# Two alternating feature-major row buffers in a state-space and feed-forward kernel: out projection inside FFN-up, LayerNorm 1 in FFN-down, DMA transposes from group 2 on

## What was changed

XT, BT and XT1 (a region of HID) go. Two buffers FM0 and FM1 take their place: group g keeps xn, then Y, then x2, then z all in FM[g % 2]. The out projection of group g+1 and its LayerNorm 2 move to the middle of FFN-up of group g, after 12 of its 24 weight pairs, and the steps of LayerNorm 2, the DMA transposes of x2 and the addition of the mixer output are spread between the hidden products of its second half. LayerNorm 1 of group g+2 moves to FFN-down of group g, with its DMA transposes and token-wise delta. DMA transposes and the token-wise delta now begin with group 2 instead of group 5 (x2 goes by DMA from group 1 on); only the first two groups use TensorE for transposes of xn and for delta. The mean row that the token-wise delta needs is made in MLP-down of group 0 instead of group 3.

```diff
@@ -27,8 +27,7 @@
 INV_D = 1.0 / 1024.0
 
 
-
-NPE = 5
+FO = 12
 
 
 LAST = NG - 1
@@ -60,8 +59,9 @@
             stage("G", g + 1)
         stage("M2", g)
         stage("S", g + 1)
-        stage("F", g)
+        out.extend(("F", g, j) for j in range(FO))
         stage("O", g + 1)
+        out.extend(("F", g, j) for j in range(FO, NPAIR["F"]))
         stage("FD", g)
     return out
...
@@ -128,13 +128,11 @@
         GG = GTGG[:, 4096:8192]
         HA = GTGG[:, 4096:8192]
         ZA = GTGG[:, :].bitcast(F32)
-        XT = sb("XT", 4096, BF16)
-        Y = XT
-        BT = sb("BT", 4096, BF16)
+
+        FM = [sb("FM0", 4096, BF16), sb("FM1", 4096, BF16)]
         HID = sb("HID", KH * G, BF16)
         HB = HID[:, KF * G:KH * G]
         ZA0 = HID[:, 0:8192].bitcast(F32)
-        XT1 = HID[:, 8192:12288]
         SW = [X[2][:, 0:PAIR], X[2][:, PAIR:2 * PAIR], HID[:, 0:4096].bitcast(F32), HID[:, 4096:8192].bitcast(F32)]
         RING = [sb(f"W{i}", PAIR, BF16) for i in range(NS)]
...
 
-                if g < NPE:
-                    t.wait_ge(a_xT, 4 * g + 4)
-                else:
-                    t.wait_ge(d_xT, 64 * (g - NPE + 1))
-                gate_groups(g, range(16), XT, bank_wait)
+                t.wait_ge(d_xT, 64 * (g - 1))
+                gate_groups(g, range(16), FM[g % 2], bank_wait)
...
@@ -435,23 +428,21 @@
                         else:
                             t.wait_ge(v_p0, 2)
                     else:
-                        li = last_on_bank(48, i)
+                        li = last_on_bank(2 * FO, i)
                         t.wait_ge((a_fg, v_h)[li % 2], 24 * (g - 1) + li // 2 + 1)
                     for k in range(KD):
                         c0 = 1024 * (k % 2) + 512 * h
-                        ins = t.matmul(ps[i % 8][:, :], Y[:, k * G + tau * P:k * G + (tau + 1) * P],
+                        ins = t.matmul(ps[i % 8][:, :], FM[g % 2][:, k * G + tau * P:k * G + (tau + 1) * P],
                                        ws[k // 2][:, c0:c0 + 512], start=(k == 0), stop=(k == KD - 1))
                     ins.then_inc(p_o, 1)
 
             def mlp1(g):
-                if g < NPE:
-                    t.wait_ge(a_x2T, 4 * g + 4)
+                if g == 0:
+                    t.wait_ge(a_x2T, 4)
                 else:
-                    t.wait_ge(d_x2T, 64 * (g - NPE + 1))
+                    t.wait_ge(d_x2T, 64 * g)
                 for i in range(KH):
-                    if 0 < g < NPE - 1 and 24 <= i < 28:
-                        t.wait_ge(a_xT, 4 * (g + 1) + i - 24 + 1)
-                    elif i >= 8:
+                    if i >= 8:
                         t.wait_ge(a_m1, 32 * g + i - 7)
                     elif g == 0:
                         t.wait_ge(a_g, 16 + last_on_bank(16, i) + 1)
@@ -459,10 +450,7 @@
                         t.wait_ge(v_fd, 8 * (g - 1) + last_on_bank(8, i) + 1)
                     if i % 2 == 0:
                         w = pair("M1", g, i // 2)
-                    fm_group(i % 8, w, 1024 * (i % 2), BT, p_m1)
-                    if 0 < g < NPE - 1 and i == 23:
-                        t.wait_ge(a_m1, 32 * g + 20)
-                        transposes(HA, (0, 1, 2, 3), v_xh, 4 * (g + 1), p_xT)
+                    fm_group(i % 8, w, 1024 * (i % 2), FM[g % 2], p_m1)
 
             def tm_half(name, g, h, n_pairs, done, used, bank_wait, hid_wait, tps=(0, 1)):
 
                    for jj in tm_half("M2", g, h, 8, p_m2, p_m2w, bank_wait, hid_wait):
-                        if 0 < g < NPE - 1 and h == 0 and jj == 0:
-                            t.wait_ge(a_g, 16 * (g + 1) + 16)
-                            delta(g + 1, XT)
-                            if g == NPE - 2:
-                                mean_row()
+                        if g == 0 and h == 0 and jj == 1:
+                            t.wait_ge(a_m1, KH)
+                            mean_row()
...
-            def ffn_up(g):
+                        fm_group(i % 8, w, 1024 * (i % 2), FM[LAST % 2], p_f)
+
+            def ffn_up(g, pairs):
                 t.wait_ge(d_zT, 64 * g + 64)
-                for m in range(KF):
+                for m in pairs:
                     w = pair("F", g, m)
                     for i in (2 * m, 2 * m + 1):
-                        if i >= 8:
+                        if 2 * FO <= i < 2 * FO + 8:
+                            t.wait_ge(v_o, 8 * (g + 1) + i - 2 * FO + 1)
+                        elif i >= 8:
                             t.wait_ge((a_fg, v_h)[i % 2], 24 * g + m - 3)
                         else:
                             li = last_on_bank(16, i)
                             t.wait_ge((v_bm, v_u)[li % 2], 8 * (g + 1) + li // 2 + 1)
-                        fm_group(i % 8, w, 1024 * (i % 2), BT, p_f)
+                        fm_group(i % 8, w, 1024 * (i % 2), FM[g % 2], p_f)
 
             def ffn_down(g):
                 def bank_wait(i):
-                    if g + 1 < NG:
-                        t.wait_ge(v_o, 8 * (g + 1) + last_on_bank(8, i) + 1)
-                    else:
-                        li = last_on_bank(48 + 2 * NHALF, i)
-                        t.wait_ge((a_fg, v_h)[li % 2], 24 * g + li // 2 + 1)
+                    li = last_on_bank(48 + (2 * NHALF if g == LAST else 0), i)
+                    t.wait_ge((a_fg, v_h)[li % 2], 24 * g + li // 2 + 1)
 
 ...
@@ -584,9 +567,7 @@
                                 pass
                         return
                     for jj in tm_half("FD", g, h, 6, p_fd, p_fdw, bank_wait, hid_wait):
-                        if g + 1 < NPE and h == 1 and jj == 3:
-                            t.wait_ge(v_fd, 8 * g + 4)
-                            transposes(HB, (0, 1, 2, 3), v_x2h, 4 * (g + 1), p_x2T)
+                        pass
 
             t.wait_ge(v_id, 1)
...
@@ -608,8 +589,9 @@
                 mlp2(g)
                 if g + 1 < NG:
                     state(g + 1)
-                    ffn_up(g)
+                    ffn_up(g, range(FO))
                     out_proj(g + 1)
+                    ffn_up(g, range(FO, KF))
                 else:
                     last_ffn_up()
...
@@ -678,30 +660,30 @@
                     ac.wait_ge(v_sc, 8 * g + c + 1)
                     if c == 0:
                         ac.wait_ge(v_v1, g + 1)
-                    ac.activation(Y[:, c * G:(c + 1) * G], HS[c % 2][:, :], AF.Identity).then_inc(a_y, 1)
+                    ac.activation(FM[g % 2][:, c * G:(c + 1) * G], HS[c % 2][:, :], AF.Identity).then_inc(a_y, 1)
                     ac.activation(HC[:, c:c + 1], HS[c % 2][:, G - 1:G], AF.Identity).then_inc(a_hc, 1)
 
-            def evict_x2T(g, taus):
+            def evict_first_x2T(taus):
                 for tau in taus:
-                    ac.wait_ge(p_x2T, 4 * g + tau + 1)
-                    ac.activation(BT3[:, :, tau * P:(tau + 1) * P],
+                    ac.wait_ge(p_x2T, tau + 1)
+                    ac.activation(FM3[0][:, :, tau * P:(tau + 1) * P],
                                   pt[tau].rearrange("p (k t) -> p k t", k=KD), AF.Identity).then_inc(a_x2T, 1)
 
             def transpose_xn(g):
+                ac.wait_ge(p_f, 48 * (g - 1))
                 for tau in range(NT):
                     ac.wait_ge(v_xh, 4 * g + tau + 1)
-                    ac.dma_start_transpose(XT3[:, :, tau * P:(tau + 1) * P],
+                    ac.dma_start_transpose(FM3[g % 2][:, :, tau * P:(tau + 1) * P],
                                            HA[:, tau * D:(tau + 1) * D]).then_inc(d_xT, 16)
 
-            def transpose_x2(g):
-                for tau in range(NT):
-                    ac.wait_ge(v_x2h, 4 * g + tau + 1)
-                    ac.dma_start_transpose(BT3[:, :, tau * P:(tau + 1) * P],
-                                           HB[:, tau * D:(tau + 1) * D]).then_inc(d_x2T, 16)
+            def transpose_x2(g, tau):
+                ac.wait_ge(v_x2h, 4 * g + tau + 1)
+                ac.dma_start_transpose(FM3[g % 2][:, :, tau * P:(tau + 1) * P],
+                                       HB[:, tau * D:(tau + 1) * D]).then_inc(d_x2T, 16)
 
             def transpose_z(g, tau):
                 ac.wait_ge(a_z, 4 * g + tau + 1)
-                ac.dma_start_transpose(BT3[:, :, tau * P:(tau + 1) * P],
+                ac.dma_start_transpose(FM3[g % 2][:, :, tau * P:(tau + 1) * P],
                                        HB[:, tau * D:(tau + 1) * D]).then_inc(d_zT, 16)
 
...
@@ -729,16 +711,11 @@
                 for m in range(KH):
                     if g == 0 and m == 0:
                         ac.wait_ge(v_xz, 4)
-                    if g == 0 and m == 16:
-                        ac.wait_ge(v_v1, 2)
-                        ac.wait_ge(p_dl, 2)
                     ac.wait_ge(p_m1, 32 * g + m + 1)
                     ac.activation(HID[:, m * G:(m + 1) * G], ps[m % 8][:, :], AF.Gelu,
                                   bias=CBM1[:, m:m + 1]).then_inc(a_m1, 1)
-                    if 0 < g < NPE - 1 and m == 23:
```

(175 more changed lines are left out.)

1 line of the change is left out of this document (removed).

## What the kernel has to compute

```python
def block(x):                       # x: 32 x 2048 x 1024, f32
    xn = layernorm(x) * n1w + n1b
    gate, gg = split(silu(xn @ gate_w + gate_b))         # 1024 -> 2 x 1024
    u  = (xn * gate) @ state_w + state_b                 # 1024 -> 1024
    Bm = gg @ state_w + state_b
    delta = softplus(mean(xn @ state_w + state_b, -1))   # one number per token
    y = scan(h = exp(-delta) * h + delta * Bm * u)       # along the tokens
    x = x + y @ out_w + out_b
    x2 = layernorm(x) * n2w + n2b
    return x + gelu(x2 @ mlp_w1 + b1) @ mlp_w2 + b2      # 1024 -> 4096 -> 1024

def ffn(z):                         # int32 weights, scaled by 1/127
    return (silu(z @ wg.T) * (z @ wu.T)) @ wd.T          # 1024 -> 3072 -> 1024

x = x + block(layernorm(x))
x = x + ffn(layernorm(x))
```

## Where the time went without the edit

| | |
|---|---|
| three runs | 4947.55, 5582.99, 5926.78 us |
| profiled execution, its own time | 4952.94 us |
| span of the profiled execution (slowest core) | 4951.4 us |
| spans of the eight cores | 4940.7 to 4951.4 us |
| mean granted TensorE clock of the cores | 0.999 to 1.000 |
| TensorE busy | 4902.2 us (99%), 23056 matmuls |
| VectorE busy | 1863.7 us (38%) |
| ScalarE busy | 1067.1 us (22%) |
| chain that ended last | PE 96%, DMA 2% |
| HBM | read 874.08 MB, written 77.64 MB |

### One profiled run, no edit

The page is one execution under the profiler, slowest core; times in us unless marked ns, Lnnn a source line. Parts: engine busy times, 40 slices in busy tenths (PEclk is TensorE's granted clock), DMA queues, the critical chain, the costliest instruction groups (busy, mean ns, idle before and its releaser), DMA issues.

```text
span 4951.4 us, 63717 instructions; the slowest of 8 cores (4940.7 to 4951.4 us)
## 1 busy us (share of the span) xinstructions
PE 4902.2 (99%) x23056; PEld 2242.7 (45%) x23056; DVE 1863.7 (38%) x3018; ACT 1067.1 (22%) x1658; POOL 125.4 (3%) x241
## 2 busy tenths in 40 slices
PE   6999999999999999999999999999999999999999
PEld 3444444444444444444444444444444444444445
DVE  6244341443424434143451434424244242443411
ACT  3222213222122211222112121121211212112121
POOL 0111110000000000000000000000000000000000
PEclk9999999999999999999999999999999999999999
DMA  9989999988775766848657586775756757576553
GB/s 242 185 144 189 166 167 231 182 217 211 201 197 147 193 158 161 200 132 216 148 176 181 147 200 153 179 177 142 190 159 179 175 146 190 167 186 148 161 165 124
DMA packets 383261, 870.45 MB, mean 176 GB/s; under 512 B 191984, under 2 KB 192112, under 8 KB 378736
## 3 DMA queue, kind: packets, MB, share of 16 engines
q1 hardware_dynamic: 179520, 697.48, 49.6%
q0 software_dynamic: 34128, 124.27, 16.1%
q10 hardware_dynamic: 169312, 44.63, 6.7%
HBM read 874.08 MB, written 77.64 MB: 192 GB/s over the span
## 4 chain that ended last, share of the span: by engine, by line
PE 96%; DMA 2%; ACTq 1%; issue 0%; DVE 0%; SPq 0%; ACT 0%; POOL 0%; DVEq 0%; POOLq 0%
PE ps L322 60%; PE ps L480 30%; PE ps L442 4%; DMA W<-s_G 1%; DMA W<-w_G 1%; PE ps L527 1%; DMA BT<-HID 0%; DMA s_G<-W 0%; ACTq L699 0%; PE ps L333 0%; ACTq L704 0%; DMA X<-x_in 0%; SPq L273 0%; POOL W L310 0%; DVE BN L830 0%
## 5 line engine op out<-in xcount | busy, mean ns | idle before, releaser
L322 PE MATMUL ps<-BT,W 128*128 128x512 bf16 x10112 | 2190.6, 379 | 6.7 <-DMA BT<-HID 5.8
L480 PE MATMUL ps<-W,HID 128*128 128x512 bf16 x7168 | 1553.6, 379 | 0.0
L322 PEld LDWEIGHTS ps<-BT,W 128*128 128x128 bf16 x10112 | 989.5, 98 | 1201.8 <-issue 11.7
L480 PEld LDWEIGHTS ps<-W,HID 128*128 128x128 bf16 x7168 | 701.1, 98 | 844.3
L1043 DVE SCALAR_TENSOR_TENSOR HID<-ps,FS 128x512 bf16<-128x512 f32 x360 | 247.7, 691 | 796.0 <-PE ps L322 756.1
L322 PE MATMUL ps<-GTGG,W 128*128 128x512 bf16 x2048 | 447.0, 380 | 6.4 <-DVE TMP L928 3.3
L736 ACT ACTIVATE HID<-ps,CBM 128x512 bf16<-128x512 f32 x512 | 343.5, 688 | 491.4 <-PE ps L322 475.6
L322 PE MATMUL ps<-XT,W 128*128 128x512 bf16 x1920 | 418.6, 380 | 1.4 <-ACT XT L623 1.4
L757 ACT ACTIVATE FS<-ps 128x512 f32<-128x512 f32 x360 | 212.9, 597 | 914.5 <-PE ps L322 914.2
L988 DVE TENSOR_TENSOR X<-X,ps 128x512 f32<-128x512 f32 x120 | 77.1, 684 | 720.8 <-PE ps L480 720.8
L322 PEld LDWEIGHTS ps<-GTGG,W 128*128 128x128 bf16 x2048 | 200.6, 98 | 249.8 <-issue 10.1
(11 more groups left out here) (103 smaller groups left out, 1654.9 us busy)
## 6 DMA issues: line engine op xcount, KB each, us to landing
W<-s_M SPq DMA_DIRECT2D x407, 512.0 KB, 5.2
W<-s_F SPq DMA_DIRECT2D x304, 512.0 KB, 3.7
W<-s_FD SPq DMA_DIRECT2D x152, 512.0 KB, 3.8
W<-s_G SPq DMA_DIRECT2D x120, 512.0 KB, 6.1
W<-w_M POOLq DMA_DIRECT2D x105, 512.0 KB, 14.6
W<-w_F POOLq DMA_DIRECT2D x80, 512.0 KB, 7.2
W<-s_S SPq DMA_DIRECT2D x60, 512.0 KB, 13.1
W<-s_O SPq DMA_DIRECT2D x60, 512.0 KB, 3.9
```

The lines of the kernel that those rows point to most:

```text
L322: ins = t.matmul(ps[bank][:, :], w[:, c0 + k * P:c0 + (k + 1) * P], rhs[:, k * G:(k + 1) * G], start=(k == 0), stop=(k == KD - 1))
L480: ins = t.matmul(ps[i % 8][:, :], HID[:, k * G + tau * P:k * G + (tau + 1) * P], w[:, 512 * kk:512 * (kk + 1)], start=(k == 0), stop=(k == ...
```

## Expected

TensorE was taken to bound the kernel, busy 4902.2 of 4951.4 us. From the fastest run's 4947.55 us, about 20 us less for removed work and waits, plus 2 us for DMA transposes, gave 4930 us, range 4916 to 4960.

## Timing with the edit

The kernel now needs 3.3% more time.

| | kernel before | changed kernel |
|---|---|---|
| undisturbed executions | 4947.55 to 4952.42 us | 5092.95 to 5145.47 us |
| ratio of these executions | | 1.0333, 95% interval 1.0258 to 1.0408 |

The change makes the kernel 3.3% slower. In half of the executions of either kernel, the profiled one of the changed kernel (5187.02 us) among them, one die ran at a lower granted clock and took longer, so the times compared in this document are those of the other, undisturbed executions. Its span was 5079.1 us against 4942.7 us for core 0 of the kernel before.

A forecast was written before the change was run, and what follows sets the result against it.

The forecast's parts named there:

- The prediction's saving of 19.4 us: On TensorE: seven sets of transposes removed, 13.7 us, and 24 delta matmuls of groups 2 to 4, 5.7 us.
- What was taken off TensorE: Seven transpose sets (13.7 us), 24 delta matmuls (5.7 us) and short waits beside them (1 us): about 20 us off.
- Moving removes no work, and VectorE has the room: Moving out projection and LayerNorms saves nothing itself; VectorE can fit LayerNorm 2 between FFN-up's hidden products, which wait 796.0 us.
- the 796.0 us that the prediction gave: The time VectorE's hidden products were said to wait for TensorE, taken as room for LayerNorm 2.
- Seven more sets of DMA transposes under a DMA share of up to 0.94: 2 us: Added DMA transposes must land before MLP-up and the gates while DMA is loaded; this was put at 2 us lost.
- The counter-case it named, 4985 us: Full DMA queues in the first four groups delay transposes or weights at seven places by 8 us each, or VectorE delays.
- Its other half: The counter-case's alternative: VectorE holds back banks in FFN-up by 3 us in each of 15 groups, also giving 4985 us.

## Afterwards

### Why the prediction was wrong

It gave 4930 us (4916 to 4960, 95% within 2%); the changed kernel took 5092.95 us and more, 3.3% longer than before.

**The main cause.** From group 2 on, ScalarE hands over the DMA transposes of the rows of LayerNorm 1 (xn), from group 1 on those of LayerNorm 2 (x2), and it exchanges delta, one number for each token, through DRAM, while the weights are still being cast in, which goes on to about 1500 us. In that time one hand-over took up to 29.4 us on core 0 instead of 1.3, and the 4 KB store of delta up to 78.0 us to land (on core 3). The PSUM evictions stand behind these instructions in ScalarE's program and started only after them, so TensorE filled its eight banks and stopped, for 32.5 us in the longest case on core 0. The casts are not needed for it: with the early transposes back on TensorE, one transpose of group 5 took 22.7 us to issue while loads of bf16 weights held 64.3% of the DMA engines and no cast ran. That the early transposes and the exchange of delta cost the time, and nothing else in the change does, was tested from both sides: the new order and buffers without them took 4949.85 to 4955.44 us (before: 4948.79 to 4958.24), the old order with them 5110.38 to 5114.78 us, a ratio of 1.0326 where the whole change had 1.0333. The path to TensorE differs: in the old order the transposed x2 itself came late (69.6 us of waits on the slowest core), since its transposes took up to 30.4 us to issue and up to 56.5 us to land, and the evictions were behind 47.1 us. No run moved these issues to the queue of another engine, and none had the early transposes without the early exchange of delta.

**The sum on core 0.** It took 136.4 us longer (5079.1 less 4942.7). The prediction's saving of 19.4 us has to be added: 155.8 us were lost. New waits behind ScalarE's evictions make 95.8 us (51.8 + 26.8 + 17.2; on cores 0 to 3 95.8 to 128.4), waits for weights 30.9 us (18.6 + 5.5 + 4.2 + 2.6). The rest, 29 us, fits matmuls at a lower clock. From 150 to 1650 us, where the mean granted clock was 0.96, core 0 loaded 6227 weights, one for each matmul; at the pace of the late windows, 1390 in 300 us, they need an estimated 1344 us, and the stretch less its 131.3 us of waits is 1368.7 us, so about 25 us more. The windows of core 0 behind the 32.5 us wait show one case:

```profile
480.00:500.00 20.00, 18.36 (x72) 7.76 (x74) 0.00 (x0) 10.76 (x17) 0.53 (x1) 0.82 1.31 80
500.00:520.00 20.00, 19.89 (x92) 9.08 (x93) 0.00 (x0) 8.25 (x12) 0.33 (x1) 1.00 0.89 171
```

TensorE had stood still from 449 to 481.6 us, and the granted clock fell to 0.50 in that pause. It was still 0.50, 1.2 instead of 2.4 GHz, in the first 5 us of work, to 486.6 us, and 1.00 from 487.6 us on. In the first window 18.36 us of work held 74 weight loads, that is 248 ns for a matmul in the mean, and in the second it was 19.89 / 93 = 214 ns. That is 2.5 us for this pause.

**What was taken off TensorE: right.** 248 matmuls fewer, as counted, and no longer wait at the start. What they save was not measured by itself.

**"Moving removes no work, and VectorE has the room": right.** With the order alone changed, no wait of TensorE after the start was over 4.5 us. (The hidden products' waits for TensorE were 756.1 us; the 796.0 us that the prediction gave is their idle time for all reasons.)

**"Seven more sets of DMA transposes under a DMA share of up to 0.94: 2 us": this step failed, and with it the exchange of delta, which had no term of its own.** The step asked whether the transposed data and the weights would be there in time. The weights cost 30.9 us on core 0, though with xn back on TensorE and x2 still by DMA the slowest core had no wait for them. The transposed data was in time: it landed up to 64.9 us after the issue on core 0, and TensorE waited for it 0.8 us at most on any core. The step did not ask what the issuing engine does in the meantime. It took the issue as free, and the page does not count it as busy. ScalarE's queue in the kernel before already showed z's transposes taking up to 4.3 us to issue in the first groups, where 1.3 was usual (core 0; duration in ns, min/median/max):

```profile
L704 ACTq DMA_TRANSPOSE BT<-HID x16: 1249/2016/4294, 269.8 to 1204.9; - x16
```

With the casting queue at 79.7% of the 16 engines from 360 to 450 us, 20.3% were free, and ScalarE's queue then used 25.5%. The Trainium skill, "DMA: Bandwidth & Descriptors", section "Queues, rings and completion order", says that each DMA engine goes round between its queue rows packet by packet. No run here shows these turns: the rows give totals alone, 6374 packets of ScalarE's queue (1.58 MB) against 3113 of the casts. That a hand-over stops when the queue can't take more fits the measured issues, but no run here measured how much the queue holds.

**The counter-case it named, 4985 us.** It had the place right, full DMA queues in the first groups at seven places, and both the path and the size wrong: with 8 us for each place it let the data or the weights come late, where in truth the evictions stopped, for up to 59.9 us at a time on the slowest core in the run with only x2's transposes back on TensorE. Its other half, VectorE holding back banks by 3 us in each of 15 groups of FFN-up, did not come: TensorE waited 2.9 us in all for the hidden products on core 0. It also left out delta's round trip through DRAM. With the transposes of xn and x2 back on TensorE up to group 4, that trip (waits of 24.7 to 39.7 us in all on each core) and, on some cores, the xn of group 5 kept the kernel at 5014.04 and 5022.28 us.

**Why z's transposes hurt less.** The transposes of LayerNorm 3's rows, z, were on ScalarE's queue before the change too, in the same groups, in the state stage, and took 4.4 us at most on core 0 of the changed kernel (13.3 us on core 2). In a window there, from 260 to 300 us, the casting queue had 54.1% of the engines, not 79.7%. That this is the reason was not tested, and the place alone does not spare them: with the old order and the early transposes they took up to 24.0 us.

### What to carry to other kernels

An instruction that starts a DMA is not free for the engine that holds it: where the DMA engines were full here, it held that engine's queue, and everything behind it, however idle the engine looked on the page. Before putting DMA issues or waits for a DMA on a queue that also evicts PSUM, look at how long issues of that kind took in that very stretch, not at their median, and keep TensorE's own transposes (1.95 us a set here) while the DMA engines are loaded. A kernel whose bottleneck is 99% busy can gain little more than what is taken off it, here 19.4 us by the sum, but can lose much more to a queue that was never near its limit.

### What the runs showed of the hardware that was not expected

- Issue of one SBUF-to-SBUF DMA transpose of 128 x 1024 bf16 by ScalarE: 1.3 us on lightly loaded DMA engines, up to 29.4 us on core 0 and 43.4 us on core 1 with them full. The issue of a 4 KB store took 0.38 us in the median and up to 14.6 us on core 0.
- Landing of the same transpose: 3.2 us at best, up to 64.9 us on core 0 and 76.4 us on core 2 under load. Landing of the 4 KB store to DRAM in 4-byte elements: 8.8 us at best, 78.0 us at worst, both on core 3.
- In a 32.5 us pause of TensorE the granted clock fell to 0.50, and it stayed there for the first 5 us of work after the pause.
